# A gated cross-attention block: token integers in the keys' bank, two scale tiles, and a new order of stages on every engine

## The diff under test

The transposed token integers and their scales go to `b_ps` instead of `y_ps`, with the waits that this needs. The scale of the result gets two tiles of its own in turn, so that results of one chunk may follow the scales of the next. The broadcast load of `keep` and the load of the mask rows become two stages. The lists of all five engines are reordered.

```diff
--- before.py
+++ after.py
@@ -162,6 +162,7 @@
         square = sb("square", [P, HID])
         hsum = sb("hsum", [P, PAIRS])
         hs = sb("hs", [P, 8, PAIRS])
+        out_scale = [sb(f"out_scale{i}", [P, PAIRS]) for i in range(2)]
         in_scale = sb("in_scale", [P, PAIRS])
         hq_f = sb("hq_f", [P, 2, HID])
         bias_p = hq_f[:, :, :].rearrange("p a t -> p (a t)").bitcast(BF16)[:, 0:3 * (HID + P)]\
@@ -178,8 +179,7 @@
         y_ps = psum("y_ps", [P, 512])
         qT_ps = y_ps[:, 0:256].bitcast(BF16)
         qT_int = y_ps[:, 0:256].bitcast(I16)
-        in_ps = y_ps[:, 0:320].bitcast(BF16)
-        scaleT_ps = y_ps[:, 256:320].bitcast(BF16)
+        in_ps = b_ps[:, 0:320].bitcast(BF16)
         y_out = y_ps[:, 320:448]
         sum_ps = y_ps[:, 448:450]
         bias_ps = y_ps[:, 320:448]
@@ -307,13 +307,15 @@
                 after(sp, ctx_T, c - 2, 1, 1)
                 sp.dma_start(ctx_t[c % 2][:, :, :], ctx_v[c]).then_inc(ctx_in[c % 2], 16)
 
-            def mask_rows(c):
+            def keep_rows(c):
                 if c == 0:
                     constant_rows()
                     sp.wait_ge(mask_set, 16 * 4)
                 after(sp, k_ready, c - 2, 1, 1)
                 sp.dma_start(keep[c % 2][:, :], mask_rows_d[3, c * TOK:(c + 1) * TOK].partition_broadcast(P))\
                   .then_inc(keep_in[c % 2], 16)
+
+            def mask_rows(c):
                 after(sp, t_done, c - SPREADS, BATCHES, BATCHES)
                 sp.dma_start(k_s[c % SPREADS][MASK_ROW:MASK_ROW + 3, :, :, :].rearrange("p i n t -> p (i n) t"),
                              mask_rows_d[0:3, c * TOK:(c + 1) * TOK].unsqueeze(1).to_broadcast([3, H, TOK]))\
@@ -394,8 +396,8 @@
                       .then_inc(rows_set, 16)
 
             def step(i):
-                order = ((load_x, 9), (spread_q, 7), (store, 2), (maxima, 6), (spread_k, 7), (load_ctx, 9),
-                         (mask_rows, 9))
+                order = ((spread_k, 6), (mask_rows, 7), (keep_rows, 8), (load_ctx, 9), (store, 2), (load_x, 9),
+                         (spread_q, 7), (maxima, 6))
                 for stage, ahead in order:
                     c = i + ahead
                     if 0 <= c < CH and not (stage == load_x and c == 0):
@@ -563,20 +565,19 @@
 
                 after(pe, xq_ready, c, 1, 1)
                 after(pe, scale_ready, c, 1, 1)
-                after(pe, y_ready, c, PAIRS, 0)
-                for j in range(PAIRS):
-                    nc.tensor.transpose(qT_ps[:, j * P:(j + 1) * P], xq[:, j, :], ident_b[:, :])
-                nc.tensor.transpose(scaleT_ps, scale_p[:, :, :].rearrange("p j n -> p (j n)"), ident_b[:, :])\
+                if c + 3 < CH:
+                    after(pe, k_ready, c + 3, 1, 1)
+                after(pe, hid_ready, c, PAIRS, 0)
+                for j in range(PAIRS):
+                    nc.tensor.transpose(in_ps[:, j * P:(j + 1) * P], xq[:, j, :], ident_b[:, :])
+                nc.tensor.transpose(in_ps[:, TOK:TOK + P], scale_p[:, :, :].rearrange("p j n -> p (j n)"), ident_b[:, :])\
                   .then_inc(xq_T, 1)
 
             def hidden(c, j):
                 if j == 0:
                     after(pe, xqT_ready, c, 1, 1)
-                if c + 3 < CH:
-                    if j == 0:
-                        after(pe, k_ready, c + 3, 1, 1)
-                    if j == 1:
-                        after(pe, v_ready, c + 3, 2, 2)
+                if j == 1 and c + 3 < CH:
+                    after(pe, v_ready, c + 3, 2, 2)
                 if j >= 2:
                     after(pe, hid_ready, c, PAIRS, j - 1)
                 to = (b_ps, a_ps)[j % 2][:, :]
@@ -586,15 +587,15 @@
                   .then_inc(h_done, 1)
 
             def step(i):
-                order = ((hidden, -2, 0), (scores_max, 0, 3, 0), (scores_max, 0, 3, 1), (hidden, -2, 1),
-                         (project_out, -1), (max_transposes, 0), (hidden, -2, 2), (hidden, -2, 3), (x_transposes, 2),
-                         (ctx_transposes, 2), (project_q, 2), (project_k, 2), (scores, 0, 0), (scores, 0, 1),
-                         (project_v, 2), (scores, 0, 2), (scores, 0, 3), (values, 0, 0), (scores, 0, 4),
-                         (hidden_T, -2, 0), (values, 0, 1), (down, -2, 0), (scores, 0, 5), (hidden_T, -2, 1),
-                         (scores, 0, 6), (scores, 0, 7), (down, -2, 1), (values, 0, 2), (scores_max, 1, 0, 0),
-                         (hidden_T, -2, 2), (values, 0, 3), (down, -2, 2), (scores_max, 1, 0, 1),
-                         (scores_max, 1, 1, 0), (hidden_T, -2, 3), (scores_max, 1, 1, 1), (down, -2, 3),
-                         (scores_max, 1, 2, 0), (in_transposes, -1), (scores_max, 1, 2, 1), (att_transposes, 0))
+                order = ((scores_max, 0, 2, 1), (hidden, -2, 0), (scores_max, 0, 3, 0), (scores_max, 0, 3, 1),
+                         (hidden, -2, 1), (down, -3, 2), (project_out, -1), (max_transposes, 0), (hidden, -2, 2),
+                         (hidden, -2, 3), (x_transposes, 2), (hidden_T, -3, 3), (project_q, 2), (ctx_transposes, 2),
+                         (scores, 0, 0), (scores, 0, 1), (project_k, 2), (project_v, 2), (down, -3, 3),
+                         (scores, 0, 2), (scores, 0, 3), (hidden_T, -2, 0), (values, 0, 0), (values, 0, 1),
+                         (scores, 0, 4), (scores, 0, 5), (down, -2, 0), (scores, 0, 6), (hidden_T, -2, 1),
+                         (scores, 0, 7), (values, 0, 2), (down, -2, 1), (scores_max, 1, 0, 0), (scores_max, 1, 0, 1),
+                         (values, 0, 3), (scores_max, 1, 1, 0), (scores_max, 1, 1, 1), (in_transposes, -1),
+                         (hidden_T, -2, 2), (att_transposes, 0), (scores_max, 1, 2, 0))
                 for stage, ahead, *part in order:
                     c = i + ahead
                     if 0 <= c < CH:
@@ -682,12 +683,12 @@
                                      scale=in_scale[:, j:j + 1]).then_inc(hid_ready, 1)
 
             def step(i):
-                order = ((gelu, -2, 1), (squares, -2, 0), (max_out, 0), (gelu, -2, 2), (gelu, -2, 3),
-                         (squares, -2, 1), (x_out, 2), (squares, -2, 2), (ctx_out, 2), (squares, -2, 3), (q_out, 2),
+                order = ((x_out, 2), (squares, -2, 2), (squares, -2, 3), (q_out, 2), (ctx_out, 2), (hidden_T, -3, 3),
                          (exponentials, 0, 0), (exponentials, 0, 1), (exponentials, 0, 2), (exponentials, 0, 3),
-                         (hidden_T, -2, 0), (exponentials, 0, 4), (exponentials, 0, 5), (hidden_T, -2, 1),
-                         (exponentials, 0, 6), (exponentials, 0, 7), (hidden_T, -2, 2), (hidden_T, -2, 3),
-                         (v_out, 2), (in_out, -1), (att_out, 0), (gelu, -1, 0))
+                         (v_out, 2), (hidden_T, -2, 0), (exponentials, 0, 4), (exponentials, 0, 5),
+                         (hidden_T, -2, 1), (exponentials, 0, 6), (exponentials, 0, 7), (in_out, -1),
+                         (hidden_T, -2, 2), (att_out, 0), (gelu, -1, 0), (gelu, -1, 1), (squares, -1, 0),
+                         (max_out, 1), (gelu, -1, 2), (gelu, -1, 3), (squares, -1, 1))
                 for stage, ahead, *part in order:
                     c = i + ahead
                     if 0 <= c < CH:
@@ -783,8 +784,8 @@
 
             def step(i):
                 order = ((k_parts, 4), (centre, 2), (root_hidden, 1), (base_out, 1), (hidden_integers, 1, 0),
-                         (hidden_integers, 1, 1), (root_token, 2), (hidden_integers, 1, 2), (hidden_integers, 1, 3),
-                         (q_parts, 5), (token_integers, 2), (root_norm, 6))
+                         (root_token, 2), (hidden_integers, 1, 1), (q_parts, 5), (hidden_integers, 1, 2),
+                         (hidden_integers, 1, 3), (token_integers, 2), (root_norm, 6))
                 for stage, ahead, *part in order:
                     c = i + ahead
                     if 0 <= c < CH:
@@ -1016,7 +1017,7 @@
                 nc.vector.tensor_scalar(hs[:, 1, :], hsum[:, :], HID * RMS_EPS, None, ALU.add).then_inc(hs_var, 1)
 
             def hidden_scale(c):
-                top, _, g, amax, inv, factor, out_scale = (hs[:, n, :] for n in range(7))
+                top, _, g, amax, inv, factor = (hs[:, n, :] for n in range(6))
                 after(dve, hs_step, c, HS_STEPS, PAIRS)
                 after(dve, hs_g, c, 1, 1)
                 nc.vector.tensor_tensor(amax, top, g, ALU.mult).then_inc(hs_step, 1)
@@ -1025,7 +1026,7 @@
                 after(dve, hs_step, c, HS_STEPS, PAIRS + 2)
                 nc.vector.reciprocal(inv, amax).then_inc(hs_step, 1)
                 after(dve, hs_step, c, HS_STEPS, PAIRS + 3)
-                nc.vector.tensor_scalar(out_scale, amax, w_inv[:, 1:2], None, ALU.mult)
+                nc.vector.tensor_scalar(out_scale[c % 2][:, :], amax, w_inv[:, 1:2], None, ALU.mult)
                 nc.vector.scalar_tensor_tensor(factor, g, 127.0, inv, ALU.mult, ALU.mult).then_inc(hs_ready, 1)
 
```

(15 more changed lines are left out.)

## The program it belongs to

```python
x = x + tanh(g_xattn) * attention(layernorm(x), ctx, ctx, mask)  # softmax(q k^T / sqrt(8)) v, then w_o
x = x + tanh(g_ffn) * ffn(layernorm(x))
def bitlinear(x, w, b):                       # ffn: bitlinear 128->512, exact gelu, bitlinear 512->128
    xn = rmsnorm(x)
    scale = 127 / max(abs(xn))                # per token
    return (round(xn * scale) / scale) @ weight_quant(w).T + b
```

## Where the time went without the edit

| what | before |
| --- | --- |
| device time, median of 3 runs | 627.04 us (615.39 to 629.22) |
| profiled execution, its own time | 620.99 us |
| its span | 619.2 us |
| TensorE matmuls busy | 485.9 us (78%) |
| TensorE weight loads busy | 335.4 us (54%) |
| VectorE busy | 370.8 us (60%) |
| ScalarE busy | 304.1 us (49%) |
| GpSimd busy | 306.9 us (50%) |
| mean granted TensorE clock | 0.671 |

### Its profile

The page is one execution under the profiler, slowest core; times in us unless marked ns, Lnnn a source line. Parts: engine busy times, 40 slices in busy tenths (PEclk is TensorE's granted clock), DMA queues, the critical chain, the costliest instruction groups (busy, mean ns, idle before and its releaser), DMA issues.

```text
span 619.2 us, 17171 instructions
## 1 busy us (share of the span) xinstructions
PE 485.9 (78%) x6832; PEld 335.4 (54%) x6832; DVE 370.8 (60%) x1085; ACT 304.1 (49%) x543; POOL 306.9 (50%) x413
## 2 busy tenths in 40 slices
PE   0433797989997989888889989988988887978443
PEld 0222576575765756555657575655755565856211
DVE  7464464647574778585775657485757575563432
ACT  0110324645646484656474645646464646373441
POOL 2262418254645656564747264555656464251512
PEclk9975657565758595776866565868577685575655
DMA  4369558253656556564737254655555343100000
GB/s 113 57 106 103 98 89 134 44 74 53 96 74 80 90 69 105 81 91 64 105 53 104 49 72 75 89 77 82 89 70 86 55 66 54 25 22 19 0 17 17
DMA packets 60490, 44.05 MB, mean 71 GB/s; under 512 B 5900, under 2 KB 60156, under 8 KB 60412
## 3 DMA queue, kind: packets, MB, share of 16 engines
q1 hardware_dynamic: 60411, 42.97, 46.5%
HBM read 12.49 MB, written 4.26 MB: 27 GB/s over the span
## 4 chain that ended last, share of the span: by engine, by line
PE 63%; issue 10%; DVE 9%; ACT 8%; SPq 5%; DMA 3%; POOL 1%; DVEq 0%; ACTq 0%; POOLq 0%
PE o_ps L480 12%; PE s_ps L449 8%; PE t_ps L466 5%; PE y_ps L498 5%; PE t_ps L550 5%; PE y_ps L491 4%; PE a_ps L520 4%; PE t_ps L540 3%; ACT hqT L667 3%; ACT probs L616 3%; PE b_ps L524 2%; PE b_ps L585 2%; PE a_ps L507 2%; PE a_ps L585 2%; PE b_ps L583 2%
## 5 line engine op out<-in xcount | busy, mean ns | idle before, releaser
L763 POOL TENSOR_SCALAR centred<-x,mv 128x128 f32<-128x128 f32 x64 | 44.9, 718 | 143.3 <-DVE mv L959 143.3
L920 DVE TENSOR_REDUCE row_max<-s_ps 128x8 f32<-128x512 f32 x128 | 84.8, 686 | 48.2 <-PE s_ps L449 45.8
L480 PE MATMUL o_ps<-v_s,probs 128*64 128x18 f32 x2048 | 91.9, 236 | 5.5 <-issue 5.2
L667 ACT ACTIVATE hqT<-y_ps 128x512 bf16<-128x512 int16 x64 | 38.2, 597 | 115.1 <-PE y_ps L491 115.1
L480 PEld LDWEIGHTS o_ps<-v_s,probs 128*64 128x64 f32 x2048 | 85.6, 172 | 12.0 <-issue 9.2
L449 PE MATMUL s_ps<-k_s,q_s 99*64 99x128 bf16 x1024 | 72.2, 301 | 20.3 <-DVE row_max L920 10.3
L616 ACT ACTIVATE probs<-t_ps 128x512 f32<-128x512 f32 x128 | 71.1, 596 | 31.8 <-PE t_ps L466 30.0
L1037 DVE SCALAR_TENSOR_TENSOR y_t<-y_ps,hs,x_b 128x128 f32<-128x128 f32 x64 | 22.4, 349 | 100.4 <-PE y_ps L498 100.0
L466 PE MATMUL t_ps<-q_s,k_s 105*64 105x64 bf16 x2048 | 56.0, 208 | 23.7 <-ACT probs L616 14.6
L756 POOL TENSOR_SCALAR hq_f<-hid,hs 128x512 f32<-128x512 f32 x64 | 43.9, 692 | 60.8 <-PE y_ps L491 45.8
L449 PEld LDWEIGHTS s_ps<-k_s,q_s 99*64 99x64 bf16 x1024 | 49.7, 156 | 40.1 <-issue 24.1
(11 more groups left out here) (135 smaller groups left out, 924.8 us busy)
## 6 DMA issues: line engine op xcount, KB each, us to landing
q_s<-q_p SPq DMA_DIRECT2D x96, 128.0 KB, 4.7
k_s<-k_p SPq DMA_DIRECT2D x192, 64.0 KB
x_t<-in_x SPq DMA_DIRECT2D x16, 256.0 KB, 3.7
ctx_t<-in_ctx SPq DMA_DIRECT2D x16, 256.0 KB, 6.8
out<-y_t SPq DMA_DIRECT2D x16, 256.0 KB, 4.9
keep<-mask_rows_d SPq DMA_DIRECT2D x16, 128.0 KB, 6.6
k_s<-mask_rows_d SPq DMA_DIRECT2D x16, 48.0 KB
q_s<-maxT SPq DMA_DIRECT2D x16, 48.0 KB
```

The source lines that it names most:

```text
L480: last = nc.tensor.matmul(o_ps[b * S:(b + 1) * S, at:at + VW], probs[j % 2][:, b, hp, :], v_s[c % V_SLOTS][:, 2 * j + b, hp, :], start=Tru ...
L667: nc.scalar.activation(hqT[j % 2][:, :, :].rearrange("p t d -> p (t d)"), qT_int, ACT.Copy, bias=-LOW).then_inc(hqT_ready, 1)
L763: nc.gpsimd.tensor_scalar(centred[:, j, :], x1[c % 2][:, j, :], mv2[:, j, 0:1], 0.0, ALU.subtract, ALU.add).then_inc(centred_ready, 1)
L920: nc.vector.tensor_reduce(row_max[:, j, :, heads].rearrange("p i n -> p n i"), s_ps[f][:, :, :, :], AX.X, ALU.max).then_inc(s_maxed, 1)
```

## A guess before measuring

The prediction took TensorE to bound the steady part. Shorter waits, 18 us, and the higher clock kept longer, 13 us, made 31 us of gain, or 596 us, between 555 and 634.

## Measured

Faster: a run takes 9.9% less time than it did.

| what | before | after |
| --- | --- | --- |
| device time, median | 623.36 us (615.39 to 629.22, 4 runs) | 565.08 us (554.73 to 576.24, 4 runs) |
| ratio, 95% interval | | 0.9015 [0.8822, 0.9208] |
| profiled execution, its own time | 620.99 us | 558.69 us |
| its span | 619.2 us | 556.9 us |
| TensorE matmuls busy | 485.9 us | 432.2 us |

The kernel became 10% faster. Executions of one kernel here differ by 1 to 5%, each with a mean clock of its own, and the ratios compare the faster executions of each kernel. The clock differs in every execution, not only in the profiled ones: 0.66 to 0.70 in 20 executions of the kernel before, timed beside the experiments, and 0.73 to 0.77 in the four after.

A forecast was written before the change was run, and what follows sets the result against it.

The forecast's parts named there:

- TensorE bounds the steady part: In the 100 us from 300 us, TensorE is busy 88.80 us, VectorE 62.64, ScalarE 55.82 and GpSimd 54.06.
- the change removes no arithmetic: Whole kernel: the change moves the token integers' transposes to the keys' bank and reorders work, without removing any arithmetic.
- The direction, faster: Whole kernel: faster by over 2% given chance 0.58, within 2% 0.24, slower 0.18.
- The first term of the sum: TensorE's waits behind maxima, results and a fifth of those behind exponentials go: about 1.1 us a step, 18 us over sixteen.
- The second term: TensorE's clock: fewer gaps keep 2.4 GHz for some 1.6 us of work a step longer, about 0.8 us each, 13 us.
- The rival: Token transposes' wait, ahead of attention transposes and a score block, opens 2 us every step: 659 us; chance of slower 0.18.

## Looking back

### Why the prediction was wrong

The main cause of the measured gain is how soon TensorE's clock returns to 2.4 GHz after it has fallen. The change makes the pipeline's filled stretch, from the first output projection to the last, 58.8 us shorter (485.7 to 426.9 us) with the same matmuls and the same idle time of TensorE (58.5 and 58.4 us); what differs is the mean granted clock, 0.67 and 0.78. The clock falls about as often, 12 times before and 14 times after, but a stretch at 1.2 GHz lasts 9.2 us instead of 21.7. What brings the sooner return is in large part the new end of a step, where TensorE's transposes (of the tokens, of a hidden quarter, of the attention output) and two score blocks stand together, ahead of the first hidden projection. When that end alone was put back to the old order in the changed kernel, it took 607.64 us, so 42.6 of the 58.3 us of gain were gone, and its idle time in the filled stretch was no longer (54.6 us). Behind a wait of 0.92 us the clock then stayed low for 17 us.

- That TensorE bounds the steady part, and that the change removes no arithmetic: right. VectorE is busy 370.8 us both times.
- The direction, faster, was right; the forecast of 596 us was 31 us too slow, and the chance of faster, 0.58, was low for a change of 10%. That the stated range, 555 to 634 us, held the measured 565.08 us was luck: neither part of the sum came about as reasoned.
- The first term of the sum, 18 us from shorter waits of TensorE for the row maxima, the results and the exponentials: it did not arrive. Those waits fell (the first in the filled stretch from 8.9 to 4.1 us, the last from 14.1 to 4.8), but new ones of the same total took their place, and idle time did not change.
- The second term, 13 us from "fewer gaps should also keep the higher clock for some 1.6 us of work a step longer": this is the step that failed, in size and in reasoning. The clock brought all 58.8 us of the filled stretch, and not by fewer gaps. When VectorE's maxima were delayed again in the changed kernel, by the small operations of the token scale ahead of them (12.1 us of waits for them against 5.3), the profiled execution took 571.79 us, and the clock of its filled stretch was still 0.78: behind each of the four long waits, 1.5 to 1.9 us, the clock was back after 3.4 us, where it had stayed low for 17 to 38 us behind the five such waits before the change. The median of that kernel was 583.48 us, so the waits are not free.
- What the trace before already showed, and the prediction did not read: from 304 to 316 us TensorE is marked busy almost without a gap, and the clock stays at 0.50 all the same. The cost of that gap was less the gap than the 17 us at half the clock behind it. A sum that prices the return would have come to several us a step instead of 0.8: the step at 2.4 GHz throughout, seen after the change, takes 25.3 us, and one before, at a clock of 0.65, took 34.1.
- The rival, a new 2 us hole in every step from the token transposes' wait on the keys' bank (k_f) and the scales: it did not occur. After the change they wait once in the whole span, 1.6 us. The bank move alone, with every list as before, took 616.64 us, 0.9897 of before.

The Trainium skill, in "TensorE: Matmul & The Clock Gate", section "Part 1: The HAM clock gate (the "warmup" mystery)", says that the slow level is the default and that activity releases it. The traces agree with the two levels, 0.50 and 1.00. They also hold ten us before the change, from 306 to 316 us, in which TensorE is marked busy throughout and the clock stays at 0.50, which that sentence alone does not account for. The same page, section "HAM oscillation — how this bites in real kernels", has the slow level come back with the waits between one tile's matmuls and the next. Here the idle time is equal and the stretches are 58.8 us apart, so the waits alone do not give the time; the measurement adds the return.

Open: which property of the run of transposes and score blocks lets the clock return, which other entry of the new lists it needs (the new end of the step, in the old kernel with the new bank, gave 606.97 us), and whether the transfers' order has a share (574.88 us with the old one in the changed kernel; the intervals overlap). The counts of falls and returns are from one traced execution of each kernel.

### What to carry to other kernels

Where the granted clock moves between its two levels, list the stretches at the lower one and look at what ends each: the length of these stretches can be worth more than the gaps that begin them. What helped in this kernel, where TensorE bounds the stage, was to put its transposes and score blocks together soon after the place where a gap is likely, and to let the work under which the clock stayed low (here the hidden and output projections) follow; whether that carries over is to be tried. Compare TensorE's idle time and its busy time separately before a gain is put down to fewer waits.

### What the runs showed of the hardware

Behind the same wait of TensorE the clock returned after very different times: 1.87 us for the maxima before the change, and 17 us at 1.2 GHz behind it; 1.88 us in the changed kernel with the maxima delayed, and 3.4 us behind it.

Holes of 1 to 3 us came in the middle of equal matmuls, where the profile shows nothing that they wait for ("issue"): after the change, 2.26 us at 277.86 us after 30 of 32 `values` matmuls, and 3.04 us in the changed kernel with the old end of the step. A packet of 16 KB on the instruction queue starts at 277.35 us and takes 1.14 us, with the DMA engines' share at 1.10 from 276 to 278 us; ahead of each of the five such holes after the change, of 1.0 to 2.3 us, one of the 54 packets starts, by 0.5 to 1.9 us. That the matmuls wait there for their instructions is inferred, not tested.

At 2.4 GHz one step takes 25.3 us and VectorE is busy in 22.14 of them, so that VectorE would be close to the next bound.
